# Attention products of a small transformer kernel on array tiles of half the size, one group of tokens per period

## What was changed

A chunk of 64 tokens is split into two sub-chunks of 32 (`par` 0 and 1). The scores of a sub-chunk take 32 output columns of the array, so eight 64x32 tiles; the values contract over 32 tokens, so eight 32x64 tiles, with a PSUM bank for each batch element and parity. The states are kept for each sub-chunk (8 instead of 4 for a group). A group's scores take the two banks that the queries use, and a group is done in one period, not in two halves. The output product lags two groups instead of one. One of the four evictions of queries goes from ScalarE to VectorE. Core of the diff (the removed lines of the rewritten functions stand in the listing above):

```diff
-        q_bank, p_bank, w_bank = (0, 1), (2, 3), (4, 5)
-        r_bank, var_bank, tr_bank, par_bank, hook_banks = (6, 7), 6, 7, 0, (0, 1)
-        first_state_bank = 6
+        q_bank, p_bank, w_bank = (0, 1), (0, 1), ((2, 3), (4, 5))
...
+                if c:
+                    pool.wait_ge(in_mm, 2 * (m - PAIRS) + 2)
+                    nc.gpsimd.tensor_copy(g_sb[:, p, 0, 0, :], g_next[:, p, :]).then_inc(g_own, 1)
+                    done += 1
+                states = st_sb[:, :, :, :].rearrange("p k q d -> p (k q) d")
+                for k in range(2 * KC if c + 1 < NCG else 2 * KC - 1):
+                    if c + k:
+                        pool.wait_ge(g_own, done)
+                    dst = g_sb[:, p, k + 1, 0, :] if k + 1 < 2 * KC else g_next[:, p, :]
+                    nc.gpsimd.tensor_tensor(dst, g_sb[:, p, k, 0, :], states[:, k, :], ALU.add).then_inc(g_own, 1)
+                    done += 1
...
+            def values(m, j):
+                for par in range(2):
+                    act.wait_ge(w_mm, 4 * m + 2 * j + par + 1)
                     if m >= 2:
                         act.wait_ge(r_mm, m - 1)
-                    dst = w_t[:, m % 2, j, :, 128 * xx:128 * xx + 128].rearrange("p h (k t) -> p k h t", k=2)
-                    nc.scalar.activation(dst, bank[w_bank[j]][:, :].rearrange("p (k h t) -> p k h t", k=2, h=HP),
+                    dst = w_t[:, m % 2, j, :, :].rearrange("p h (k q t) -> p q k h t", k=KC, q=2)[:, par]
+                    nc.scalar.activation(dst, bank[w_bank[j][par]][:, :].rearrange("p (k h t) -> p k h t", k=KC, h=HP),
                                          ACT.Copy).then_inc(w_done, 1)
...
-                if m < 3:
-                    last = nc.vector.tensor_copy(st_sb[:, :, :],
-                                                 bank[first_state_bank][:, GT:2 * GT].rearrange("p (k d) -> p k d", k=KC))
-                else:
-                    for j in range(2):
-                        last = nc.vector.tensor_copy(st_sb[ROWS[j], :, :],
-                                                     bank[r_bank[j]][ROWS[j], GT:2 * GT].rearrange("p (k d) -> p k d", k=KC))
+                for par in range(2):
+                    last = nc.vector.tensor_copy(st_sb[:, :, par, :],
+                                                 bank[r_bank[par]][:, GT:2 * GT].rearrange("p (k d) -> p k d", k=KC))
                 last.then_inc(state_done, 1)
+            def queries(m):
+                dve.wait_ge(q_mm, 4 * m + 4)
+                if m >= 2:
+                    dve.wait_ge(w_mm, 4 * m - 4)
+                nc.vector.tensor_copy(q_sb[:, m % 2, 1, 2:4, :],
+                                      bank[q_bank[1]][:, :].rearrange("p (a t) -> p a t", a=2)).then_inc(q_dve, 1)
...
+            def mask_scores(m):
                 for h2 in range(2):
...
+                    dve.wait_ge(sc_mm, 2 * m + h2 + 1)
+                    if m >= 2:
+                        dve.wait_ge(w_mm, 4 * m - 4)
+                    nc.vector.tensor_tensor(o_sb[:, m % 2, h2, :].rearrange("p (a t) -> p a t", t=SUB),
+                                            bank[p_bank[h2]][:, :].rearrange("p (a t) -> p a t", t=SUB),
+                                            mask[:, 0:SUB].unsqueeze(1).broadcast_to((128, KC * HP, SUB)),
                                             ALU.mult).then_inc(o_done, 1)
...
+            def scores(m):
                 c, p = m // PAIRS, m % PAIRS
...
+                pe.wait_ge(q_act, 3 * m + 3)
+                pe.wait_ge(q_dve, m + 1)
+                if m == 0:
+                    pe.wait_ge(e_done, 1)
+                for k in range(KC):
                     for j in range(2):
...
+                        for par in range(2):
+                            t0 = CH * k + SUB * par
+                            for h2 in range(2):
+                                last = mm(bank[p_bank[h2]][GROUPS[2 * j + par], 128 * k:128 * k + 128].rearrange(
+                                              "p (h t) -> p h t", h=HP),
+                                          s_t[ROWS[h2], 2 * p + j, GT * c + t0:GT * c + t0 + SUB],
+                                          q_sb[ROWS[h2], m % 2, j, :, t0:t0 + SUB])
+                                if k == KC - 1 and j == 1 and par == 1:
+                                    last.then_inc(sc_mm, 1)
             def inter(m, xx):
                 c, p = m // PAIRS, m % PAIRS
...
+                if xx == 0:
+                    if m:
+                        pe.wait_ge(w_done, 4 * m)
+                    else:
+                        pe.wait_ge(t_act, NU - 1)
+                        pe.wait_ge(t_dve, NU - 1)
+                    if m == HOOK - 1:
+                        pe.wait_ge(bo_done, 1)
+                    if m == HOOK:
+                        pe.wait_ge(lg_done, 1)
+                    if m == HOOK + 2:
+                        pe.wait_ge(gt_done, 1)
+                    if m == HOOK + 3:
+                        pe.wait_ge(wbo_done, 1)
                 pe.wait_ge(g_done, 2 * m + 2)
...
+                for k in range(2 * xx, 2 * xx + 2):
+                    for par in range(2):
+                        if c + k + par == 0:
+                            continue
+                        first = k == (1 if c + par == 0 else 0)
+                        t0 = CH * k + SUB * par
+                        for j in range(2):
+                            for h2 in range(2):
+                                last = mm(bank[w_bank[j][par]][ROWS[h2 ^ j], 128 * k:128 * k + 128].rearrange(
+                                              "p (h t) -> p h t", h=HP),
+                                          g_sb[ROWS[h2], p, 2 * k + par, h2 ^ j, :],
+                                          q_sb[ROWS[h2], m % 2, j, :, t0:t0 + SUB], start=first, stop=False)
+                last.then_inc(in_mm, 1)
+            def values(m):
+                pe.wait_ge(o_done, 2 * m + 2)
+                pe.wait_ge(in_mm, 2 * m + 2)
+                for k in range(KC):
+                    at = slice(128 * k, 128 * k + 128)
                     for j in range(2):
...
+                        for par in range(2):
+                            keys = GROUPS[2 * j + par]
+                            for h2 in range(2):
+                                last = mm(bank[w_bank[j][par]][ROWS[h2 ^ j], at], s_tok[keys, m % 4, k, :],
+                                          o_sb[keys, m % 2, h2, at], start=False)
+                            if k == KC - 1:
+                                last.then_inc(w_mm, 1)
...
+            def state(m):
+                pe.wait_ge(st_done, m + 1 if m < 2 else min(m + 2, NG))
+                if m >= 4:
+                    pe.wait_ge(std_done, m - 3)
                 for k in range(KC):
                     for j in range(2):
...
+                        for par in range(2):
+                            keys = s_tok[GROUPS[2 * j + par], m % 4, k, :]
+                            last = mm(bank[r_bank[par]][ROWS[j], GT + D * k:GT + D * k + D], keys, keys)
                 last.then_inc(state_mm, 1)
...
+            for m in range(NG - 1):
                 queries(m + 1, 0)
-                inter(m, 0)
-                scores(m, 1)
-                values(m, 0)
-                queries(m + 1, 1)
-                if m == 0:
-                    state_and_rows(2)
-                if m >= 1:
-                    outputs(m - 1)
-                    residual(m - 1)
-                if 1 <= m < NG - 2:
-                    state(m + 2)
+                if m >= 2:
+                    outputs(m - 2)
                 if m in (HOOK - 1, HOOK, HOOK + 2, HOOK + 3):
-                    pe.wait_ge(q_done, 4 * m + 8)
+                    pe.wait_ge(w_done, 4 * m - 2)
...
+                queries(m + 1, 1)
+                if m >= 2:
+                    residual(m - 2)
+                if m + 3 < NG:
+                    token_rows(m + 3)
+                inter(m, 0)
+                scores(m + 1)
                 inter(m, 1)
-                scores(m + 1, 0)
-                values(m, 1)
-                if m >= 1:
-                    variance(m - 1)
-                if 1 <= m < NG - 3:
-                    token_rows(m + 3)
+                if m >= 2:
+                    variance(m - 2)
+                values(m)
+                if m + 2 < NG:
+                    state(m + 2)
...
-    dup = np.stack([np.eye(D), np.triu(np.ones((D, D))), np.full((D, D), 1.0 / D), center], axis=1)
+    dup = np.stack([np.eye(D), np.tile(np.triu(np.ones((SUB, SUB))), (2, 2)), np.full((D, D), 1.0 / D), center], axis=1)
```

More of the change, by code:

```diff
@@ L21 @@
 CH = 64
+SUB = 32
 GT = 256
@@ L42, in build @@
     ROWS = (slice(0, 64), slice(64, 128))
+    GROUPS = [slice(32 * g, 32 * g + 32) for g in range(4)]
     w_dram = nc.dram_tensor("w_dram", (EXP, NTOK), f32, kind="Internal").ap()
@@ L88, in build @@
         wbo_t = sb("wbo_t", [128, NTOK])
+        with ExitStack() as behind:
```

(171 more changed lines are left out.)

147 lines of the change are left out of this document (46 added, 101 removed).

## The program it belongs to

```python
h = _L0_tok_ref(x, L0_tok_W)                       # x (8, 64, 128, 64) -> h (8, 1024, 64)
h = _layernorm(h + _L0_attn_ref(h, Q, E))          # Q, E (8, 64, 64)
h = _layernorm(h + _L0_ffn_ref(h, ...))            # 8 experts, 3 layers of 64x64
...
def _L0_attn_ref(s, Q, E):
    qs = jnp.einsum('bti,hij->bhtj', s, Q)
    Omega = jnp.einsum('bhtj,buj->bhtu', qs, s)
    mask = jnp.tril(jnp.ones((n_t, n_t), dtype=s.dtype))
    Omega = Omega * mask
    es = jnp.einsum('hij,buj->bhui', E, s)
    r = jnp.einsum('bhtu,bhui->bti', Omega, es)
    return r
```

## Where the time went without the edit

| | before |
|---|---|
| device time, median of 3 | 321.03 us (319.16 to 321.26) |
| the profiled execution | 320.71 us, span 318.8 us |
| PE busy | 311.4 us, 98% |
| PEld (weight loads) busy | 244.1 us, 77% |
| DVE busy | 209.1 us, 66% |
| ACT busy | 164.0 us, 51% |
| POOL busy | 57.3 us, 18% |
| matmul records | 5397 |
| granted clock, mean | 0.996 |

### Its profile

The page is one execution under the profiler, slowest core; times in us unless marked ns, Lnnn a source line. Parts: engine busy times, 40 slices in busy tenths (PEclk is TensorE's granted clock), DMA queues, the critical chain, the costliest instruction groups (busy, mean ns, idle before and its releaser), DMA issues.

```text
span 318.8 us, 12313 instructions
## 1 busy us (share of the span) xinstructions
PE 311.4 (98%) x5397; PEld 244.1 (77%) x5397; DVE 209.1 (66%) x365; ACT 164.0 (51%) x299; POOL 57.3 (18%) x131
## 2 busy tenths in 40 slices
PE   8999999999999999999999999899999999999994
PEld 6688998876999888898878898697554655677752
DVE  2144338637576677666686677546898768787885
ACT  3044473345644564544544845455748658556731
POOL 0000002404222333221332212200401101100100
PEclk9999999999999999999999999999999999999998
DMA  7999992010000000000000004100000051110112
GB/s 283 377 365 411 368 415 102 3 36 2 4 2 2 5 2 2 6 2 2 2 4 2 4 2 118 22 2 2 2 2 0 3 144 59 34 35 2 35 35 66
DMA packets 7913, 23.64 MB, mean 74 GB/s; under 512 B 1525, under 2 KB 4125, under 8 KB 6837
## 3 DMA queue, kind: packets, MB, share of 16 engines
q1 hardware_dynamic: 6820, 21.72, 18.8%
q10 hardware_dynamic: 1040, 1.14, 1.1%
HBM read 20.73 MB, written 2.13 MB: 72 GB/s over the span
## 4 chain that ended last, share of the span: by engine, by line
PE 96%; DVE 2%; issue 1%; ACT 1%
PE bank L840 96%; DVE o_sb L591 1%; DVE o_ln L832 0%; ACT w_t L398 0%; ACT h L421 0%; PE bank L1308 0%; DVE warm L527 0%; DVE o_ln L780 0%; DVE y_sb L814 0%; ACT sqf L517 0%; DVE rstd L829 0%; ACT ex L426 0%; DVE var L824 0%; DVE rstd L775 0%; PE bank L1082 0%
## 5 line engine op out<-in xcount | busy, mean ns | idle before, releaser
L840 PE MATMUL bank<-x_sb,a_w 64*64 64x256 f32 (+1 forms) x1024 | 57.2, 371 | 0.0
L398 ACT ACTIVATE w_t<-bank 128x512 f32<-128x512 f32 x63 | 34.3, 595 | 43.1 <-PE bank L840 43.1
L840 PEld LDWEIGHTS bank<-x_sb,a_w 64*64 64x64 f32 x1024 | 46.7, 133 | 8.2 <-issue 0.3
L749 DVE SCALAR_TENSOR_TENSOR h2w<-bank,nb,w_bc 128x512 f32<-128x512 f32 x64 | 44.8, 745 | 7.9 <-PE bank L840 7.4
L591 DVE TENSOR_TENSOR o_sb<-bank,dup 128x512 f32<-128x512 f32 x64 | 41.1, 683 | 9.4 <-PE bank L840 9.1
L840 PE MATMUL bank<-h,w_s 64*64 64x512 f32 x256 | 39.0, 595 | 0.3 <-ACT h L421 0.3
L544 DVE COPY s_t<-bank 64x256 f32<-64x256 f32 x32 | 19.4, 606 | 29.9 <-PE bank L840 29.6
L373 ACT ACTIVATE s_t<-bank 64x256 f32<-64x256 f32 x32 | 19.8, 618 | 37.1 <-PE bank L840 36.8
L840 PE MATMUL bank<-x_t,w_s 64*64 64x512 f32 x256 | 38.3, 592 | 0.0
L285 POOL TENSOR_TENSOR g_sb<-g_sb,st_sb 128x64 f32<-128x64 f32 x60 | 19.2, 320 | 105.1 <-DVE st_sb L563 38.9
L421 ACT ACTIVATE h<-bank,scb 128x512 f32<-128x512 f32 x32 | 24.9, 777 | 25.2 <-PE bank L840 25.1
(11 more groups left out here) (119 smaller groups left out, 407.6 us busy)
## 6 DMA issues: line engine op xcount, KB each, us to landing
x_sb<-in_x SPq DMA_DIRECT2D x8, 1152.0 KB, 9.3
x_sb<-in_x SPq DMA_DIRECT2D x8, 896.0 KB, 14.3
w_bc<-w_dram SPq DMA_DIRECT2D x4, 512.0 KB, 6.9
result<-o_ln SPq DMA_DIRECT2D x7, 256.0 KB, 2.2
wg<-in_L_tok_W SPq DMA_DIRECT2D x1, 306.0 KB
e_nat<-in_L_attn_E ACTq DMA_DIRECT2D x2, 128.0 KB, 12.4
g_bc<-in_L_ffn_g ACTq DMA_DIRECT2D x1, 256.0 KB, 15.5
s_bc<-in_L_ffn_v ACTq DMA_DIRECT2D x1, 256.0 KB, 18.1
```

The costliest lines, as they stand in the source:

```text
L398: nc.scalar.activation(dst, bank[w_bank[j]][:, :].rearrange("p (k h t) -> p k h t", k=2, h=HP), ACT.Copy).then_inc(w_done, 1)
L749: nc.vector.scalar_tensor_tensor(h2w[:, n % 2, j, ep, :], bank[z2_bank(s, j)][:, :], nb2[:, ep:ep + 1], w_bc[:, ep, cols], ALU.max, ALU.mu ...
L840: return nc.tensor.matmul(o, lhs_t, rhs, start=start, stop=stop, skip_group_check=True)
```

## Timing with the edit

The edit cost 3.9% of the run time.

The changed kernel takes 333.44 us (median of 4, 331.54 to 336.36) where the kernel before takes 321.14 us (median of 4): a ratio of 1.039, with a 95% interval of 1.029 to 1.049. The profiled executions have spans of 329.7 and 318.8 us, 10.9 us apart, both at a granted clock of 0.996. The prediction was 312 us, faster. Every device time here is the median of a kernel's fast runs; a run more than 1.5% above the fastest of the same kernel is left out.

A forecast was written before the change was run, and what follows sets the result against it. TensorE was taken to bound the attention stage; 1.4 us saved per group, against 0.2 us for states and 0.65 us for shape changes, left 0.55 to 0.6 us, about 9 us over 16 groups: 312 us, range 303 to 323.

The forecast's parts named there:

- Scores and values: 1.0 us each instead of 1.7: Attention stage on TensorE: eight tiles halve the column time of scores and of values, so 1.4 us less per group.
- bound of 17 ns a record: Scores and values: weight loads start 17 ns apiece, so 64 records take up to 1.1 us instead of 0.86.
- Changes of the tile shape: 0.16 us each, 0.65 us per group: TensorE's attention loop: the tile shape changes four times a group, adding 0.16 us per change, 0.65 us per group.
- The states: 0.2 us more: States on TensorE: 32 records where it had 16, no longer hidden behind the residual, about 0.2 us added.
- Evictions fit: Evictions beside TensorE: GpSimd's doubled adds have over a period of slack, and VectorE masks half as much.
- The strongest way to the other side: Shape changes cost 0.3 us, records 20 ns or more; a group gains 0.9, pays 1.4 us: 329 us; slower had chance 0.17.

## Looking back

### Why the prediction was wrong

The prediction took what scores and values save, laid against it what is added, and had 0.55 to 0.6 us left per group, 312 us in all. The time was 333.44 us. Two steps failed: the sum has no term for the supply of instructions, and the evictions, which it took to fit, did not. The main cause of the slowdown is the supply of TensorE's instructions, which the prediction didn't have at all: with scores and values in half as many matmuls of twice the width, on the same tiles, with the same column time and evictions (and other products than the reference), the time fell from 333.4 to 323.4 us, within half a per cent of the kernel before (ratio 1.004). About 8 of these 10 us were stops of TensorE at the ends of instruction packets. Without them the change would still have gained nothing, because of the smaller terms below.

- **Scores and values: 1.0 us each instead of 1.7.** Right, and on the careful side. The values took 0.97 us from start to start, the scores 1.08 us with a change of shape in it, so about 0.9. The prediction's bound of 17 ns a record, read from 28 weight loads with little work behind each, was no limit of the engine: the 64 weight loads of a batch of scores start 12.4 ns apart and their matmuls 14.1 ns. The gain is about 1.6 us per group, 25 us over 16 groups.
- **The supply of instructions.** Missing. The prediction asked how fast single records can come, not how fast a long stream can. Dense batches stand in a row: inter, scores, inter, values, states. Counted over the weight loads between 82 and 212 us, 127 pairs, the content of one packet, last 3.7 us in the median and 2.7 at the least; before it was 6.3 and 4.4 us, and with half the instructions in scores and values 4.9 and 3.3. Eleven stops inside a batch of the changed kernel, 8.7 us together between 85 and 225 us, lie at multiples of 126.6 loads from each other, and each ends 2.2 to 2.9 us after an instruction packet begins in the DMA records (one begins at 157.83 us, and the loads that had stopped at 158.6 go on at 160.03). With half as many matmuls in scores and values one such stop was left. In the kernel before, no batch of the periods up to 195 us stopped like that. The page "Runtime: NRT & Kernel Launch" of the Trainium skill, section "Instruction fetch mechanics", says that 16 KiB blocks, of 256 instructions, are fetched while the current one runs, and that the crossing is mostly hidden. The block size is what this case's packet count gives (256); the crossing was hidden in the kernel before and not in the changed one (8.7 us of stops), so here the measurement decides.
- **Changes of the tile shape: 0.16 us each, 0.65 us per group.** Right. With scores, values and states on 64x64 tiles at the same column time (half of their products left out), the stretch that held the four changes was 4.44 us instead of 5.09, and the kernel took 317.59 us instead of 323.39. That is 5.8 us and not 10, because 0.27 us per group only covered another wait. One more matmul per group on a 64x32 tile, ahead of the output product, put 0.18 us more before it than the same matmul on a 64x64 tile. "TensorEngine Tiling (Array Packing)" of the Trainium skill, section "Key Properties", says that changing the tiling mode drains the engine; the trace agrees, with 0.15 to 0.2 us per change in a full stream.
- **The states: 0.2 us more.** Mis-sized. They had run beside the residual on the two other tiles. In the kernel before, states with residual and variance with token rows took 0.44 and 0.43 us. Now residual and token rows share 0.46 us, and variance and states stand alone with 0.53 and 0.62 us, each with a change of shape in it: 0.42 us more per group without the two changes.
- **Evictions fit.** Wrong in two places. The output product waits 0.26 us in each period until VectorE has copied the states out of the shared banks. With the states put ahead of the values, in the kernel with half as many matmuls, that wait nearly went, but the states then waited 0.67 us for ScalarE's square root, and the time rose from 323.39 to 327.81 us. And at the start of the loop the two halves of the queries of group 1 have no work between them: TensorE stands for 2.80 us while ScalarE evicts first the last tokens (2.47 us) and then the queries (1.08 us). With two parts of inter put there, in the kernel with half as many matmuls, the last batch came 1.3 us earlier (321.29 us for 323.39). By the queries of group 2 the start costs 6.3 us in the changed kernel; 0.91 us of idle time ahead of the token rows at 59.66 us is also in it. A wait of 1.16 us for the same eviction follows in the next period.

The clean period adds up: -1.70 (columns) + 0.12 (64 records of 128 columns for 32 of 256, the clean period of 9.40 for 9.28 us) + 0.65 (shape) + 0.42 (states and variance alone) + 0.26 (wait for the copy) = -0.25 us, and 9.40 - 9.64 = -0.24. Over thirteen periods that is 3.1 us, which the gaps took back. At the end the output product lags one group more, so one more of them (1.75 us) lies behind the loop; without the gaps the stretch from group 15 to the last logits was 38.6 us, 2.3 us longer than before, with them 40.8.

The strongest way to the other side that the prediction named (0.3 us per change, 20 ns per record, 329 us) had the direction, but neither of its conditions was met: changes cost 0.16 us in the mean, and records came at 14 to 15 ns. The slowdown came another way, by the supply of instructions.

What stays open: how much of the 6.3 us at the start each of its parts costs, beyond the idle time before group 1's second half of the queries, wasn't tried. Nor was it tried how much the load of the expert weights adds: while it runs, from 207 to 212 us in the changed kernel, instruction packets begin 5.4 us apart (at 205.9 and 211.3), and the longest stop, of 1.8 us, follows.

### What to carry to other kernels

Halving the tile halves the column time, but doubles the instructions for the same work; before such a change, count how long 127 pairs of load and matmul, one packet of instructions, last in the dense stretches, not only how fast two follow each other, and prefer fewer and wider matmuls on the small tiles. Here a median of 3.7 us for such a packet stopped TensorE eleven times, 4.9 us once, and 6.3 us, up to 195 us, not at all. Count the changes of tile shape per period and put them where the engine waits anyway. And when a saving shortens a period, look at each wait that the saved work had covered: here a copy of 0.76 us, an eviction at the start and, once the states were moved, a root on ScalarE each became one.

### What was not expected of the hardware

- Eight tiles come near to twice the rate of four: 64 records of 128 columns took 0.97 us on 32x64 tiles, start to start, and about 0.9 us on 64x32 tiles, where 32 records of 256 columns on four tiles took 1.7. Weight loads started 12.4 ns apart on 64x32 tiles and 13.2 ns on 32x64 tiles.
- TensorE stops at the end of a packet of 256 instructions when packets are used up in 3 to 4 us; stops of 0.5 to 1.8 us from load to load, in the middle of a batch, shown only as "issue", ending 2.2 to 2.9 us after a packet begins. Leaving out 64 of a group's 312 pairs, at the same column time, was worth 10 us in 333, about 8 of them such stops.
- A change of shape cost 0.15 to 0.2 us in a full stream, and nothing that could be seen right behind a wait.
